# Gated networks and experts: one unrolled pipeline over eight sequences in place of four looped blocks of two

### Which function is being tuned?

```python
    # layer 1, feed-forward, inside _layer, which is run for DEPTH = 2
    h = h @ w1 + b1
    a, g = jnp.split(h, 2, axis=-1)
    h = a * jax.nn.gelu(g, approximate=False)
    x = x + h @ w2 + b2
    ...
    # layer 2, feed-forward: 32 experts, 4 per token, a capacity, and a shared expert
    h = jax.nn.silu(jnp.einsum('ecd,edi->eci', xe, W1)) * jnp.einsum('ecd,edi->eci', xe, W3)
    ye = jnp.einsum('eci,eid->ecd', h, W2)
    ...
    out = out + jax.nn.silu(X @ sw1.T) * (X @ sw3.T) @ sw2.T
    ...
    # layer 3, feed-forward: 8 experts, 2 per token
    t1 = jnp.einsum('td,efd->tef', flat, mlp1_w) + mlp1_b
    act = _swiglu(t1, LIMIT)
    y = jnp.einsum('tei,edi->ted', act, mlp2_w) + mlp2_b
```

### What does the change do?

The loop of four passes goes. One block holds the steps of all eight sequences as straight-line code, so there is one filling and one draining of the pipeline, one clearing of the semaphores and one end of a block for each call of `experts` (four calls: the gated network twice, layer 2, layer 3). Offsets into the tokens are constants instead of functions of the loop's register. `ps_o` still has two buffers, so the first output product of a sequence waits until the tokens of the sequence two before have been added (`y_taken`). The work of a step, its order and its buffers are the same. The rest of the diff is one level of indentation and `b + r` turned into `r`.

```diff
-        def section(block, b):
-            @block.tensor
-            def _(pe):
...
-                    return pe.matmul(out, weights, cols(xnT, b + r), start=True, stop=True)
...
-                steps = [(r, u) for r in range(2) for u in range(NU)]
...
-        with nc.Fori(0, NSEQ // 2) as i:
-            with nc.Block() as block:
-                section(block, 2 * i)
-            clear(nc, ph2.sems)
...
+        ctx.callback(clear, nc, ph2.sems)
+        block = ctx.enter_context(nc.Block())
+
+        @block.tensor
+        def _(pe):
...
+                    return pe.matmul(out, weights, cols(xnT, r), start=True, stop=True)
...
+            def back(r, u):
+                n, m = r * NU + u, rows(u)
+                pe.wait_ge(gated_ready, n + 1)
+                if u == 0:
+                    at_least(pe, y_taken, r - 1)
+                O = wo[:, u, :] if u < U else shared[2][:]
+                more = b_out is not None
+                pe.matmul(ps_o[:, r % 2, :], O, gated[0:m, n % NBUF, :], start=(u == 0), stop=(u == NU - 1 and not more)).then_inc(out_done, 1)
...
+            steps = [(r, u) for r in range(NSEQ) for u in range(NU)]
+            for i in range(len(steps) + LAG):
+                if i < len(steps):
+                    front(*steps[i])
+                if 0 <= i - LAG + 1 < len(steps):
+                    gates_of(*steps[i - LAG + 1])
+                if i >= LAG:
+                    back(*steps[i - LAG])
...
+            for r in range(NSEQ):
...
+            x = cols(xT, r)
```

More of the change, by code:

```diff
@@ L1696, in experts @@
                                  "out_done", "y_ready", "y_taken"))
-        def section(block, b):
-            @block.tensor
-            def _(pe):
-                def product(out, weights, r):
-                    if xparts is None:
-                        return pe.matmul(out, weights, cols(xnT, b + r), start=True, stop=True)
[L1704 to L1732, removed]
-                steps = [(r, u) for r in range(2) for u in range(NU)]
[L1735 to L1773, removed]
@@ new lines, in experts, with product, front, gates_of @@
+        ctx.callback(clear, nc, ph2.sems)
+        block = ctx.enter_context(nc.Block())
+        @block.tensor
+        def _(pe):
+            def product(out, weights, r):
+                if xparts is None:
+                    return pe.matmul(out, weights, cols(xnT, r), start=True, stop=True)
+                for q in range(3):
+                    mm = pe.matmul(out, weights, cols(xparts[:, q, :], r), start=(q == 0), stop=(q == 2))
+                return mm
+            def front(r, u):
+                n, m = r * NU + u, rows(u)
+                at_least(pe, a_taken, n - 1)
+                A, B = (wa[:, u, :], wb[:, u, :]) if u < U else (shared[0][:], shared[1][:])
+                product(ps_a[0:m, n % 2, :], A, r).then_inc(a_ready, 1)
+                at_least(pe, b_taken, n - 1)
+                product(ps_b[0:m, n % 2, :], B, r).then_inc(b_ready, 1)
+            def gates_of(r, u):
+                n = r * NU + u
+                at_least(pe, gated_ready, n - 1)
+                if u < U and gates:
+                    pe.matmul(ps_g[:, n % 2, :], sel[:, u, :], cols(parts, r), start=True, stop=True).then_inc(g_ready, 1)
+            def back(r, u):
+                n, m = r * NU + u, rows(u)
+                pe.wait_ge(gated_ready, n + 1)
[4 more added lines that the diff above has]
+                pe.matmul(ps_o[:, r % 2, :], O, gated[0:m, n % NBUF, :], start=(u == 0), stop=(u == NU - 1 and not more)).then_inc(out_done, 1)
+                if u == NU - 1:
+                    if more:
+                        for q in range(3):
+                            pe.matmul(ps_o[:, r % 2, :], b_out[:, q, :], cols(parts, r), start=False, stop=(q == 2))
+                    pe.drain().then_inc(y_ready, 1)
+            steps = [(r, u) for r in range(NSEQ) for u in range(NU)]
[6 more added lines that the diff above has]
+                    back(*steps[i - LAG])
@@ L1774, in front, with _ @@
+        @block.scalar
+        def _(act):
+            for r in range(NSEQ):
+                for u in range(NU):
                     n, m = r * NU + u, rows(u)
                     if swiglu:
[L1776 to L1801, removed]
-                    else:
[L1803 to L1812, removed]
-                    at_least(dve, out_done, n - LAG)
-                    dve.tensor_tensor(gated[:, n % NBUF, :], lt[:, n % NBUF, :], ps_g[:, n % 2, :], ALU.mult).then_inc(gated_ready, 1)
@@ L1816, in _ @@
[L1816 to L1823, removed]
-        with nc.Fori(0, NSEQ // 2) as i:
-            with nc.Block() as block:
-                section(block, 2 * i)
-            clear(nc, ph2.sems)
+                        act.wait_ge(a_ready, n + 1)
@@ new lines, in _ @@
+                        at_least(act, a_taken, n - LAG)
+                        act.activation(sg[:, n % NBUF, :], ps_a[:, n % 2, :], ACT.Sigmoid, scale=ALPHA, bias=b_sig[:, u:u + 1]).then_inc(sg_ready, 1)
+                    elif kind == "geglu":
+                        act.wait_ge(b_ready, n + 1)
+                        at_least(act, gated_ready, n - 1)
+                        act.activation(sg[:, n % NBUF, :], ps_b[:, n % 2, :], ACT.Gelu, bias=b_lin[:, u:u + 1]).then_inc(sg_ready, 1)
+                        act.drain().then_inc(b_taken, 1)
+                    else:
+                        act.wait_ge(a_ready, n + 1)
+                        at_least(act, pr_ready, n - 1)
+                        act.activation(sg[0:m, n % NBUF, :], ps_a[0:m, n % 2, :], ACT.Silu).then_inc(sg_ready, 1)
+                        act.drain().then_inc(a_taken, 1)
@@ new lines, in finish, with _, front, back @@
+        def finish(dve, r):
+            dve.wait_ge(y_ready, r + 1)
+            x = cols(xT, r)
+            if bias is None:
+                dve.tensor_tensor(x, x, ps_o[:, r % 2, :], ALU.add).then_inc(y_taken, 1)
+            else:
+                dve.scalar_tensor_tensor(out=x, in0=ps_o[:, r % 2, :], scalar=bias[:], in1=x, op0=ALU.add, op1=ALU.add).then_inc(y_taken, 1)
+        @block.vector
+        def _(dve):
+            def front(r, u):
+                n, m = r * NU + u, rows(u)
+                if swiglu:
+                    dve.wait_ge(sg_ready, n + 1)
+                    dve.scalar_tensor_tensor(out=gl[:, n % NBUF, :], in0=ps_a[:, n % 2, :], scalar=b_glu[:, u:u + 1], in1=sg[:, n % NBUF, :],
+                                             op0=ALU.add, op1=ALU.mult).then_inc(a_taken, 1)
+                    dve.wait_ge(b_ready, n + 1)
+                    dve.tensor_scalar(lt[:, n % NBUF, :], ps_b[:, n % 2, :], b_lin[:, u:u + 1], 1.0 - LIMIT, ALU.add, ALU.max).then_inc(b_taken, 1)
+            def back(r, u):
+                n, m = r * NU + u, rows(u)
+                if kind == "geglu":
+                    dve.wait_ge(sg_ready, n + 1)
+                    dve.wait_ge(a_ready, n + 1)
+                    at_least(dve, out_done, n - LAG)
+                    dve.scalar_tensor_tensor(out=gated[:, n % NBUF, :], in0=ps_a[:, n % 2, :], scalar=b_glu[:, u:u + 1], in1=sg[:, n % NBUF, :],
+                                             op0=ALU.add, op1=ALU.mult).then_inc(gated_ready, 1)
+                    dve.drain().then_inc(a_taken, 1)
+                    return
+                if swiglu:
+                    dve.drain()
+                    dve.wait_ge(g_ready, n + 1)
+                    dve.scalar_tensor_tensor(out=pr[:, n % NBUF, :], in0=gl[:, n % NBUF, :], scalar=TOP, in1=ps_g[:, n % 2, :],
+                                             op0=ALU.min, op1=ALU.mult)
+                    dve.drain()
+                    at_least(dve, out_done, n - LAG)
+                    dve.scalar_tensor_tensor(out=gated[:, n % NBUF, :], in0=lt[:, n % NBUF, :], scalar=1.0 + LIMIT, in1=pr[:, n % NBUF, :],
+                                             op0=ALU.min, op1=ALU.mult).then_inc(gated_ready, 1)
+                    return
+                else:
+                    dve.wait_ge(sg_ready, n + 1)
+                    dve.wait_ge(b_ready, n + 1)
+                    at_least(dve, out_done, n - LAG)
+                    dst = lt if u < U else gated
+                    dve.tensor_tensor(dst[0:m, n % NBUF, :], sg[0:m, n % NBUF, :], ps_b[0:m, n % 2, :], ALU.mult).then_inc(pr_ready, 1)
+                    dve.drain().then_inc(b_taken, 1)
+                if u == U:
+                    dve.sem_inc(gated_ready, 1)
+                    return
+                dve.wait_ge(g_ready, r * U + u + 1)
+                at_least(dve, out_done, n - LAG)
+                dve.tensor_tensor(gated[:, n % NBUF, :], lt[:, n % NBUF, :], ps_g[:, n % 2, :], ALU.mult).then_inc(gated_ready, 1)
+            steps = [(r, u) for r in range(NSEQ) for u in range(NU)]
+            for i in range(len(steps) + LAG):
+                if i >= LAG:
+                    back(*steps[i - LAG])
+                    if steps[i - LAG][1] == NU - 1:
```

(3 more changed lines are left out.)

### Where does the old version spend its time?

One profiled execution on the slowest core, in us unless ns is written; L12 is line 12 of the kernel. 1 busy time (PEld: TensorE's weight loads), 2 busy tenths in 40 slices (PEclk: granted clock), 3 DMA queues, 4 the chain that ended last, 5 costly groups with the idle time before them and its releaser, 6 DMA issues. The chain is left out here.

```text
span 3605.2 us, 47827 instructions
## 1 busy us (share of the span) xinstructions
PE 2787.7 (77%) x15660; PEld 1346.5 (37%) x15660; DVE 2008.1 (56%) x3770; ACT 1731.6 (48%) x3809; POOL 1165.2 (32%) x1144
## 2 busy tenths in 40 slices
PE   6878843568888688867888776649998598986788
PEld 3578811212222344432444433434443122221433
DVE  3663378357772566623566523455555388881576
ACT  5617465315556566642666633312223067776222
POOL 0150333124432788821888611150000433301000
PEclk9988966758888899988999988859999589998899
DMA  1041000032220000000000000000000221210000
GB/s 39 23 83 18 4 0 0 9 80 54 48 37 1 21 2 2 2 7 20 1 2 1 1 7 5 1 28 1 0 0 10 53 55 47 45 20 21 2 0 23
DMA packets 87308, 69.67 MB, mean 19 GB/s; under 512 B 42936, under 2 KB 80592, under 8 KB 86832
## 3 DMA queue, kind: packets, MB, share of 16 engines
q1 hardware_dynamic: 87088, 66.93, 8.7%
HBM read 47.51 MB, written 19.40 MB: 19 GB/s over the span
## 5 line engine op out<-in xcount | busy, mean ns | idle before, releaser
L1326 DVE TENSOR_REDUCE l3a_mx<-l3a_psa 128x1 f32<-128x512 f32 x512 | 320.4, 684 | 105.5 <-PE l3a_psa L1175 101.9
L1265 ACT ACTIVATE l3a_pt<-l3a_pss 128x512 f32<-128x512 f32 x512 | 270.4, 600 | 90.4 <-PE l3a_pss L1185 86.6
L1323 DVE CUSTOM_DVE_ANT_0 l1a_psa<-l1a_psa,l1a_maskw 128x384 f32<-128x384 f32 (+3 forms) x512 | 238.9, 520 | 131.7 <-PE l1a_psa L1175 129.7
L2193 PE MATMUL l1l_psm<-l1l_w,l1l_h 128*128 128x512 f32 x512 | 260.8, 634 | 29.1 <-POOLq L2410 27.0
L1265 ACT ACTIVATE l1a_pt<-l1a_pss 128x256 f32<-128x256 f32 (+3 forms) x512 | 189.8, 447 | 155.9 <-PE l1a_pss L1185 152.7
L2295 ACT ACTIVATE l1l_p<-l1l_pss,l1l_bias,l1l_rn 128x128 f32<-128x128 f32 x512 | 227.8, 454 | 34.5 <-DVE l1l_bias L2364 16.9
L1760 ACT ACTIVATE l2fx_sg<-l2fx_psa 128x512 f32<-128x512 f32 (+1 forms) x136 | 81.2, 597 | 241.5 <-PE l2fx_psa L1705 241.5
L2429 POOL TENSOR_TENSOR l1l_turnable<-l1l_prod 128x256 f32<-128x256 f32 x256 | 180.5, 726 | 31.1 <-issue 30.6
L2417 POOL TENSOR_TENSOR l1l_rn<-l1l_ss,l1l_half 128x16 f32<-128x16 f32 x64 | 187.2, 2926 | 9.7 <-issue 9.1
L2344 DVE TENSOR_REDUCE l1l_ss<-l1l_sq 128x8 f32<-128x512 f32 x128 | 87.5, 686 | 155.5 <-ACT l1l_sq L2278 155.1
L1175 PE MATMUL l3a_psa<-l3a_kst,l3a_qst 48*128 48x512 bf16 x512 | 145.3, 423 | 28.2 <-DMA l3a_kst<-l3a_scratch 21.6
(11 more groups left out here) (527 smaller groups left out, 6341.3 us busy)
## 6 DMA issues: line engine op xcount, KB each, us to landing
l1a_scratch<-l1a_parts SPq DMA_DIRECT2D x8, 768.0 KB, 3.4
l1a_qst<-l1a_scratch SPq DMA_DIRECT2D x96, 64.0 KB
l1a_kst<-l1a_scratch SPq DMA_DIRECT2D x96, 64.0 KB
l3a_scratch<-l3a_parts SPq DMA_DIRECT2D x8, 768.0 KB, 3.3
l3a_qst<-l3a_scratch SPq DMA_DIRECT2D x96, 64.0 KB
l3a_kst<-l3a_scratch SPq DMA_DIRECT2D x96, 64.0 KB
l0t_w<-in_L_attn_toeplitz SPq DMA_DIRECT2D x32, 80.0 KB, 2.1
l_a_scratch<-l0d_tt SPq DMA_DIRECT2D x1, 2048.0 KB, 6.3
```

Of the source, the lines that this page charges most:

```text
L1265: act.activation(pt[:, n % NPT, g, q_from(kt):SEQ], ps_s[:, (n * G + g) % RING, q_from(kt):SEQ], ACT.Exp, scale=SCALE).then_inc(exped, 1)
L1323: dve.tensor_tensor_reduce(ps_a[:, (n * G + g) % RING, 0:wd], ps_a[:, (n * G + g) % RING, 0:wd], maskw[:, SEQ - wd:], 1.0, -3e38, ALU.add, ...
L1326: dve.tensor_reduce(of, ps_a[:, (n * G + g) % RING, 0:wd], AX.X, ALU.max).then_inc(a_taken, 1)
L2193: mm = pe.matmul(ps, h[:, b % 2, first:first + P], w[:, part * INNER:(part + 1) * INNER], start=True, stop=True)
```

### How long did it take before?

| | before |
|---|---|
| median of 3 runs | 3618.4 us (3605.02 to 3619.23) |
| profiled execution: own time / span | 3606.9 us / 3605.2 us |
| TensorE matmul busy | 2787.7 us (77%) |
| VectorE busy | 2008.1 us (56%) |
| ScalarE busy | 1731.6 us (48%) |
| GpSimd busy | 1165.2 us (32%) |
| mean granted TensorE clock | 0.878 |

### Faster or slower?

Run time went down by 1.4%.

| | before | after |
|---|---|---|
| median | 3613.8 us (3605.0 to 3619.2, 4 runs) | 3559.3 us (3551.0 to 3572.7, 4 runs) |
| ratio | | 0.9857, 95% interval 0.9836 to 0.9879 |
| profiled execution: own time / span | 3606.9 us / 3605.2 us | 3572.7 us / 3571.0 us |
| mean granted TensorE clock | 0.878 | 0.869 |

What follows compares the result with a forecast made beforehand. The prediction took the engine full in a step to bound each pass, with the seams between passes on the path. Removing 29 + 17 + 12 = 58 us of seams from 3618.4 us gave 3560 us, range 3540 to 3580 us.

Steps and rivals of the forecast that it cites:

- 58 us of seams: Twelve seams between passes in the four calls, all on the path: 29 + 17 + 12 = 58 us, 1.6% of the kernel.
- the time of a step: Inside a pass, bounded by the engine that is full in a step; the change leaves steps alone, so their time should stay.
- The price of a seam: Between passes: two sequences across a seam less two within a pass, same unit; 4.9 us gated network, 5.6 us layer 3.
- 29 us for the gated network: Gated network, both calls: six seams, each 12.95 - 8.09 = 4.9 us, make 29 us.
- 17 for layer 3: Layer 3: three seams, each 31.34 - 25.71 = 5.6 us, make 17 us.
- 12 us forecast: Layer 2: 11.41 us is three 2.38 us steps and 4.3 us, 4.0 kept as seam; three make 12 us.
- The new wait: Wait for the tokens of the sequence two before: claimed to be long fulfilled when reached; no time set for it.
- The other side: Twelve new straight-line stretches: slow fetching loses 6 us each against a seam's 5, about 3632 us; chance of slower 0.03.

### Why was the prediction right?

The main cause is the twelve seams that the change removed. A seam is the end of one looped pass over two sequences and the beginning of the next: the pipeline drains, a block ends, all engines meet, and TensorE starts again. The four stretches in which the changed code runs (from the first to the last nonlinearity of each call of `experts`) took 707.4 us before and 653.7 after; these 53.7 us account for the 54.5 us by which the kernel's median fell (3613.8 to 3559.3 us, ratio 0.9857, 95% interval 0.9836 to 0.9879). The prediction added up 58 us of seams and named 3560 us.

- **The steps are untouched.** The prediction kept the time of a step and counted seams alone. A unit (128 hidden columns of one sequence) of the gated network follows the one before it after 2.57 to 2.58 us both in the loop and out of it, and after the change TensorE is busy for 62.0 of 62.7 us there, for 326.9 of 331.3 in layer 2 and for 188.5 of 200.1 in layer 3. In layers 2 and 3 a sequence is 0.1 us shorter out of the loop, one to two us in all, which the prediction had put at nothing. With two looped passes of four sequences in place of four of two, and so four seams in place of twelve, the stretches took 673.0 us: 34.4 us less, where eight twelfths of 53.7 are 35.8.
- **The price of a seam, read at the same unit.** The prediction compared two sequences within a pass with two across a seam. It gave 29 us for the gated network and 17 for layer 3; measured are 30.9 and 15.5. Both misses lie mainly in the clock, which the prediction doesn't mention: it read one seam of each. In the gated network that was one with a fall of 3.4 us (4.9 us), and two of the six had a fall of 6.8 us and cost 6.2 and 6.3 us. In layer 3 it was one with a fall (5.6 us), and the one without cost 4.0 us.
- **Layer 2 was mis-sized: 12 us forecast, 7.3 measured.** Two things went wrong in that term. The seam was compared with three bare steps and 0.3 us set aside for a change of sequence; a change of sequence still costs 1.2 us in the kernel after (8.36 us less three steps of 2.38). And the seam that was read, 11.41 us, was the one of layer 2's three behind which TensorE's granted clock fell to half; the other two took 9.96 and 9.95 us. For this the sum was 4 us too high; the other two misses nearly cancelled.
- **That the time was met within 1 us is luck.** The 58 us were taken from 3618.4 us, the median of three runs of the kernel before; with a fourth run it is 3613.8, 4.6 us lower, and that made up for the sum that was too high.
- **The new wait was free, as forecast.** The first output product of a sequence now waits until the tokens of the sequence two before have been added. In the gated network two sequences lie 8.09 to 8.10 us apart throughout, as they did within a pass.
- **The other side didn't come about.** The prediction feared that straight-line code might be fetched too slowly. The instruction queues moved 3.00 MB in place of 2.74. Two of layer 3's 64 steps took 0.35 and 0.37 us longer than the same step of the other sequences (4.80 against 4.45 us, 3.26 against 2.89); why is open, and the kernel with two looped passes has such steps too (3.64 against 3.29 us in layer 2). Compared with the second sequence of a looped pass, no other step became longer by more than 0.02 us.

What the prediction treated as one price has parts, and putting them back one at a time measured them:

| kernel | the four stretches | clock at half at seams |
|---|---|---|
| looped passes of two sequences (before) | 707.4 us | 9 of 12, 37.5 us |
| the same, TensorE busy about 1 us more at each seam | 696.4 us | 2 of 12, 6.8 us |
| passes written out, each block ended, no loop | 688.4 us | 5 of 12, 17.1 us |
| two looped passes of four sequences | 673.0 us | 4 of 4, 13.7 us |
| one block, pipeline drained after each pair | 673.5 us | 1 of 12, 3.4 us |
| one block, one pipeline (after) | 653.7 us | none |

Taken off in this order, the loop is worth 19.0 us, the end of the blocks with clearing and barrier 14.9 us, the draining and filling 19.8 us. The clock runs through all three: by these runs it isn't a fourth part but goes with the idle time. TensorE's idle times ahead of its first product at the twelve seams add up to 27.9 us with the loop and 18.9 us without it (2.18 to 2.41 us a seam against 1.45 to 1.71), 8.9 us less. And 20.5 us less were spent at half clock, six falls' worth of 3.4 us; between seams of the same kernel and network, which run the same code, such a fall cost 1.2 to 1.7 us, so these are 7 to 10 us. Together that is 16 to 19 us, beside the 19.0 measured for the loop, in which the 0.1 us a sequence stand as well. That split is worked out, not run. What was run is a kernel with all its seams and one product more for TensorE at each: the clock fell at two seams instead of nine, nine falls' worth of 3.4 us less, which at 1.2 to 1.7 us each would be 11 to 15 us, and the stretches took 11.0 us less. That rests on one profile (the whole kernel's time, with its interval of 0.2% to either side, can't tell it).

Why the loop leaves TensorE idle for some 0.7 us longer at a seam wasn't separated: the branch back, the instructions fetched anew, or the offsets kept in registers. The Trainium skill (Runtime: NRT & Kernel Launch, Instruction fetch mechanics) says that a taken branch whose target isn't in the fetched pages stalls the engine until it is loaded, and that this is one reason why kernels prefer unrolling. The direction agrees with these runs; the page gives no figure, and all that the loop cost here, whatever the reason, was a third of the gain and not most of it.

### What carries over to other kernels?

Price a pipeline's seam by the distance between the same unit of two neighbouring sequences across it, less that distance within a pass; read every seam, since they differ by what TensorE's clock does behind them (9.96 against 11.41 us here for the same code). Nearly two thirds of the gain can be had without unrolling everything: fewer and longer passes gave 34.4 of 53.7 us, in proportion to the seams removed. Where a change touches a few stretches of a long kernel whose runs scatter by more than 10 us, compare the stretches and not the spans.

### What did the runs show of the hardware?

TensorE's clock fell more often the longer TensorE had stood idle ahead of its first product at a seam. With 2.2 to 2.7 us in the looped kernels it fell at 13 of 16 seams (nine of twelve with four passes a call, four of four with two), with 1.5 to 1.7 us in the passes written out at five of twelve, with 0.8 to 0.9 us in the one block with drains at one of twelve. With the added product, which left 1.3 to 1.4 us in the gated network, it fell at none of its six, and at two of the other six seams, with gaps of 1.5 to 1.9 us. These are counts of one profile each, and no run fixes a limit; two of the falls, in layer 3 of the passes written out and of the one block, began in the drain, ahead of that gap. When the clock fell, it stayed down for 3.4 or 6.8 us while TensorE was already busy again, and a fall of 3.4 us cost 1.2 to 1.7 us. The Trainium skill (TensorE: Matmul & The Clock Gate, Part 1) calls the throttled state the default from which activity releases TensorE; these rows agree, at its two levels of 1.2 and 2.4 GHz.

Draining the pipeline costs very unequal amounts, by the distance between the last units of two sequences with a drain and without: 1.9 us a seam in the gated network (9.99 against 8.09 us), 2.4 us in layer 3 where the clock didn't fall (28.01 against 25.57), and 0.2 us in layer 2 (41.90 against 41.70).

ScalarE loaded its function table again at the head of each looped pass (1.28 us each) and not once at a seam of the passes written out. At ten of the twelve seams the load was over before TensorE's product came, and at the other two ScalarE began 0.2 us after it.
